# Attention 0 with values and score bias in f32r parts, probabilities turned twice, first shared rows loaded early and no barrier for TensorE behind it

## What was changed

- The values of attention 0 are kept as two f32r parts, the high one in partitions 0 to 63 and the low one in 64 to 127 of value_s. The probabilities are written twice side by side, so that their transpose holds them in both halves; ScalarE copies it out as f32r (pT_hi), and VectorE takes the rest (pT_lo). One tile is then one f32r product over 128 partitions and one over 64, in place of an fp32 product over 64.
- The score bias is kept as two f32r rows (partitions 0 and 32 of 33, the others zero) against a tile of ones.
- Fewer filler matmuls (keep_busy_early) in a step: 2 and 1 in place of 4 and 2.
- The split of weight piece 1 and the values' bias add stand behind the setup barrier.
- The turning of the quantised weights moves wholly to step 8, and so do the last copies and the product of the scales.
- The first shared rows of batch 0 are loaded when the last batch has been scored, and split by ScalarE and VectorE before the end of attention 0. TensorE, ScalarE and VectorE signal the barrier behind attention 0 without waiting at it; TensorE waits for what it reads, and VectorE waits for the barrier before it chooses the experts.

```diff
--- before.py
+++ after.py
@@ -129,6 +129,10 @@
         eng.drain().then_inc(sem(name), 1)
         eng.wait_ge(sem(name), engines)
 
+    def leave_phase(eng, name):
+
+        eng.drain().then_inc(sem(name), 1)
+
 
...
@@ -158,7 +162,10 @@
     ones_bf = keep("ones_bf", [P, P], BF16)
     before_bf = keep("before_bf", [P, P], BF16)
     ones_f = keep("ones_f", [P, P], F32)
+    ones_r = keep("ones_r", [33, P], F32R)
+    bias_col = keep("bias_col", [P, 5, KC], F32)
...
     end_tab = keep("end_tab", [1, E + 1], I32)
     quant_at = top[0]
     score_w1 = keep("score_w1", [P, KC, B * KV], F32)
-    score_b1 = keep("score_b1", [1, B * KV], F32)
+    score_b1 = keep("score_b1", [33, B * KV], F32R)
     value_o1 = keep("value_o1", [KV, B, C], F32)
...
     score_w = [keep("score_w0", [P, KC, B * KV], F32), score_w1]
-    score_b = [keep("score_b0", [1, B * KV], F32), score_b1]
-    value_o = [keep("value_o0", [KV, B, C], F32), value_o1]
+    score_b = [keep("score_b0", [33, B * KV], F32R), score_b1]
+    value_s = keep("value_s", [P, B, C], F32R)
     Wg_sb = keep("Wg_sb", [P, KC, E], F32)
...
+    pair_lo = nc.alloc_sbuf_tensor_at("pair_lo", [P, B // 2, C], F32R, offset=half_ring)
+    pair_hi = nc.alloc_sbuf_tensor_at("pair_hi", [P, B // 2, C], F32R, offset=half_ring + 4 * 1024)
...
     shifted = here("shifted", [P, TB, KV], F32)
     probs = shifted
     probsT = here("probsT", [KV, SEQ], F32)
+    pT_lo = here("pT_lo", [KV, SEQ], F32R)
+    pT_hi = nc.alloc_sbuf_tensor_at("pT_hi", [P, SEQ], F32R, offset=half_ring + 25 * 1024)
+    probs_twice = here("probs_twice", [P, TB, 2 * KV], F32)
     rows_all = here("rows_all", [P, TILES, C], F32)
...
         def place_values(n):
             sp.wait_ge(sem("values_dve"), n + 1)
             for odd in range(2):
-                sp.dma_start(value_o[n][:, :, :].rearrange("k (p o) c -> k p o c", o=2)[:, :, odd, :],
-                             value_pair[n][odd * KV:(odd + 1) * KV, :, :]).then_inc(sem(f"values_placed{n}"), 16)
+                for part in (((value_s[0:KV, :, :].bitcast(F32), pair_hi[:, :, :].bitcast(F32)), (value_s[KV:P, :, :].bitcast(F32), pair_lo[:, :, :].bitcast(F32))) if n == 0 else ((value_o1[:, :, :], value_pair[1]),)):
+                    sp.dma_start(part[0].rearrange("k (p o) c -> k p o c", o=2)[:, :, odd, :],
+                                 part[1][odd * KV:(odd + 1) * KV, :, :]).then_inc(sem(f"values_placed{n}"), 16)
+        end_phase(sp, "setup_done")
         place_values(0)
-        end_phase(sp, "setup_done")
         place_values(1)
-        sp.wait_ge(sem("zeros_made"), 1)
...
-        repeat(sp, B, store_rows)
+        def load_rows(i):
+            at_least(sp, "sx_lo", i)
+            sp.dma_start(sx[:, :, :].rearrange("p k n -> p (k n)"), rowsT_dram[ds(i * P, P), :]).then_inc(sem("sx_loaded"), 16)
+
+        store_rows(0)
+        with sp.Fori(1, B - 1) as i:
+            store_rows(i)
+        sp.wait_ge(sem("at_scored"), B)
+        sp.wait_ge(sem("rows_stored"), 16 * (B - 1))
+        load_rows(0)
+        store_rows(B - 1)
         sp.wait_ge(sem("rows_stored"), 16 * B)
         sp.wait_ge(sem("rows_zeroed"), 16)
         sp.wait_ge(sem("values_placed1"), 32)
         end_phase(sp, "attend0_done")
 
 
-        def load_rows(i):
-            at_least(sp, "sx_lo", i)
-            sp.dma_start(sx[:, :, :].rearrange("p k n -> p (k n)"), rowsT_dram[ds(i * P, P), :]).then_inc(sem("sx_loaded"), 16)
-        repeat(sp, EARLY + 1, load_rows)
+        load_rows(1)
+        with sp.Fori(2, EARLY + 1) as i:
+            load_rows(i)
         end_phase(sp, "shared_done", 4)
 
...
         shared_low(0, 0)
         load_piece(0, 2, 0, 1)
         rstd_of("ln0", 0, 0)
-        shared_low(1, 1)
         end_phase(pool, "setup_done")
 
...
+            if isinstance(f, int) and f == 0:
+                pool.wait_ge(sem("values_placed0"), 64)
...
             if isinstance(s, int) and s == -1:
+                shared_low(1, 1)
                 shared_low(2, 0)
-                pool.wait_ge(sem("piece_split"), 3)
-                pool.memset(zeros[:, :], 0.0).then_inc(sem("zeros_made"), 1)
...
         def bias_scores(n, bank):
-            product(ps[0:1, bank, :], [(bias_col[:, 3 * n, k:k + 1], keyT[n][:, k, :]) for k in range(KC)]).then_inc(sem("scores_ps"), 1)
+            product(ps[0:33, bank, :], [(bias_col[:, 3 * n, k:k + 1].to_broadcast([P, 33]), keyT[n][:, k, :]) for k in range(KC)]).then_inc(sem("scores_ps"), 1)
...
             def out_bank(b, half, odd):
-                apart(pe, ("at_pT", after(n, b + 1)),
+                apart(pe, *([("at_pT", after(n, b + 1))] if n == 1 else []),
                       (f"at_added{half}", after(n, b)))
-                if n == 0:
+                tiles = [(slice(j * P, (j + 1) * P), ps[:, 4 + half, (j % 2) * C:(j % 2 + 1) * C]) for j in range(2 * half, 2 * half + 2)]
+                if n == 1:
+                    value = value_o1[:, ds(b, 1), :].rearrange("p b c -> p (b c)")
+                    for tok, dst in tiles:
+                        ins = product(dst, [(probsT[:, tok], value)])
+                else:
                     at_least(pe, "rows_split", 2 * b + half + 1)
-                for j in range(2 * half, 2 * half + 2):
-                    tok = slice(j * P, (j + 1) * P)
-                    terms = []
-                    if n == 0:
+                    for tok, dst in tiles:
                         for k in range(KC):
                             hi, lo = x_part["hi"][:, k, tok], x_part["lo"][:, k, tok]
-                            terms += [(hi, WoT_hi[:, k, :]), (hi, WoT_lo[:, k, :]), (lo, WoT_hi[:, k, :])]
-                    value = value_o[n][:, ds(b, 1), :].rearrange("p b c -> p (b c)")
-                    ins = product(ps[:, 4 + half, (j % 2) * C:(j % 2 + 1) * C], terms + [(probsT[:, tok], value)])
+                            for n_term, (lhsT, rhs) in enumerate(((hi, WoT_hi), (hi, WoT_lo), (lo, WoT_hi))):
+                                pe.matmul(dst, lhsT, rhs[:, k, :], start=(tok.start == 2 * half * P and k == 0 and n_term == 0), stop=False)
+                    at_least(pe, "at_pT_lo", b + 1)
+                    for tok, dst in tiles:
+                        pe.matmul(dst, pT_hi[:, tok], value_s[:, b, :], start=False, stop=False)
+                        ins = pe.matmul(dst, pT_lo[:, tok], value_s[0:KV, b, :], start=False, stop=(tok.start != 2 * half * P))
                 ins.then_inc(sem(f"at_out{half}"), 1)
...
                 for j in range(TB):
-                    ins = pe.transpose(ps[0:KV, 3, j * P:(j + 1) * P], probs[:, j, :], ident[:, :])
+                    if n == 0:
+                        ins = pe.transpose(ps[:, 3, j * P:(j + 1) * P], probs_twice[:, j, :], ident[:, :])
+                    else:
+                        ins = pe.transpose(ps[0:KV, 3, j * P:(j + 1) * P], probs[:, j, :], ident[:, :])
...
-                    pe.wait_ge(sem("values_placed0"), 32)
+                    pe.wait_ge(sem("values_placed0"), 64)
                     pe.wait_ge(sem("values_dve"), 2)
-                if n == 0 and isinstance(s, int) and s >= B - 1:
-                    for u in ((0,), (1, 2))[s - B + 1]:
+                if n == 0 and isinstance(s, int) and s == B:
+                    for u in range(3):
                         turn_quantised(u)
                 if second:
                     pe.wait_ge(sem("turned_dve"), 3)
-                if n == 0 and (not isinstance(s, int) or s < B - 1):
-                    keep_busy_early(0, 4)
+                if n == 0 and s < B:
+                    keep_busy_early(0, 2)
...
                     at_least(pe, "at_shifted", after(n, f))
-                    pe.matmul(ps[:, 2, 0:TB * KV], ones_f[0:1, :], score_b[n][:, ds(f * KV, KV)].unsqueeze(1).to_broadcast([1, TB, KV]),
+                    pe.matmul(ps[:, 2, 0:TB * KV], ones_r[:, :], score_b[n][:, ds(f * KV, KV)].unsqueeze(1).to_broadcast([33, TB, KV]),
                               start=True, stop=False)
...
+                    pe.wait_ge(sem("values_dve"), 1)
                     by_ctx(raw["k1"], ctxT, 6).then_inc(sem("keys_ps"), 1)
...
-                    pe.wait_ge(sem("scores_act"), 3)
+                    pe.wait_ge(sem("turned_dve"), 4)
                 if n == 0 and has(h):
                     if isinstance(s, int) and s == B:
                         turn_quantised(3)
                     at_least(pe, "route_xT", h)
-                    keep_busy_early(6, 2 if not isinstance(s, int) or s < B - 1 else 6)
+                    keep_busy_early(6, 1 if s < B else 6)
                     at_least(pe, "ln1_done", h + 1)
...
                 if n == 0 and isinstance(s, int) and s == B:
                     turn_quantised(4)
+                    turn_quantised(5)
+                    pe.wait_ge(sem("down_diag"), 1)
+                    for k in range(KC):
```

(152 more changed lines are left out.)

## The program it belongs to

```python
x = x + _L0_xattn_ref(_layernorm(x), ctx_1024, Wq, bq, Wk, bk, Wv, bv, Wo, bo)   # x: (8, 512, 256), ctx: (8, 64, 256)
x = x + _L0_ffn_ref(_layernorm(x), w1s, w2s, w3s, W1, W2, W3, Wg)
x = x + _L1_xattn_ref(_layernorm(x), ctx_1024, ...)
x = x + _L1_ffn_ref(_layernorm(x), ...)                                         # quantised weights

def _L0_xattn_ref(x, content_embeddings, Wq, bq, Wk, bk, Wv, bv, Wo, bo):
    queries = x @ Wq.T + bq
    keys = content_embeddings @ Wk.T + bk
    values = content_embeddings @ Wv.T + bv
    scores = jnp.einsum('bqc,bkc->bqk', queries, keys) * scale
    attn = jax.nn.softmax(scores, axis=-1)
    out = x + jnp.einsum('bqk,bkc->bqc', attn, values)
    return out @ Wo.T + bo

def _L0_ffn_ref(x, w1s, w2s, w3s, W1, W2, W3, Wg):
    shared = geglu(xf, w1s, w2s, w3s)
    idx = jnp.argmax(xf @ Wg, axis=-1)      # one expert for each row
    ...
```

## Baseline

| | before |
|---|---|
| time, median of 3 runs (us) | 1086.73 (1081.69 to 1087.41) |
| profiled execution, its own time (us) | 1090.22 |
| span of the profile (us) | 1088.6 |
| TensorE busy, matmuls | 987.1 us (91%) |
| TensorE weight loads | 783.8 us (72%) |
| VectorE busy | 527.6 us (48%) |
| ScalarE busy | 403.1 us (37%) |
| GpSimd busy | 454.1 us (42%) |
| mean granted TensorE clock | 0.956 |
| TensorE, share of the chain that ended last | 77% |

### One profiled run, no edit

How to read it: one execution, slowest core, us unless ns; L and a number is a source line. 1 busy time by engine, 2 the same in 40 slices (tenths; PEclk the granted TensorE clock), 3 DMA queues, 4 the chain that set the end, 5 groups by cost and what they waited for, 6 DMA issues and landing times.

```text
span 1088.6 us, 18102 instructions
## 1 busy us (share of the span) xinstructions
PE 987.1 (91%) x5552; PEld 783.8 (72%) x5553; DVE 527.6 (48%) x1038; ACT 403.1 (37%) x674; POOL 454.1 (42%) x277
## 2 busy tenths in 40 slices
PE   6799987999999989999999999999999789877764
PEld 3567765788788877888888888888878667632233
DVE  2377851644834432233333323332245468839987
ACT  3333323232323322323232323232223257557585
POOL 3544430077700009270788582871078042115212
PEclk9999987899999998999999999999999979969999
DMA  9560001033300002240233323230022011100028
GB/s 307 165 221 22 38 39 59 25 121 145 116 19 19 19 5 75 89 144 25 67 140 123 128 67 106 97 108 27 20 88 72 1 39 59 59 0 0 1 29 126
DMA packets 49365, 81.95 MB, mean 75 GB/s; under 512 B 5553, under 2 KB 37297, under 8 KB 49329
## 3 DMA queue, kind: packets, MB, share of 16 engines
q0 software_dynamic: 14928, 43.52, 12.9%
q1 hardware_dynamic: 32192, 37.69, 10.6%
q10 hardware_dynamic: 2208, 0.28, 0.2%
HBM read 53.95 MB, written 26.48 MB: 74 GB/s over the span
## 4 chain that ended last, share of the span: by engine, by line
PE 77%; DVE 8%; issue 5%; ACT 5%; DMA 2%; POOL 1%; POOLq 0%; DVEq 0%; ACTq 0%; SPq 0%
PE ps L908 20%; PE ps L869 15%; PE ps L935 10%; PE ps L650 10%; PE ps L880 6%; PE ps L916 3%; PE ps L798 3%; PE ps L641 2%; PE ps L646 1%; PE ps L757 1%; DMA stage<-in_L_ffn_w1s_dram 1%; DVE s_lo L1553 1%; PE ps L923 1%; ACT h_all L1274 1%; ACT sx_hi L1180 1%
## 5 line engine op out<-in xcount | busy, mean ns | idle before, releaser
L473 POOL TENSOR_TENSOR ring<-stage,ones_f 128x2048 fp32r<-128x2048 f32 x27 | 97.8, 3623 | 228.9 <-DVEq L129 112.8
L869 PE MATMUL ps<-sx_hi,ring 128*128 128x512 f32 x512 | 172.4, 403 | 10.5 <-DVE sx_lo L1541 8.3
L908 PE MATMUL ps<-ring,x_hi 128*128 x624 | 179.2, 409 | 2.5 <-DVE x_lo L1577 2.5
L1567 DVE TENSOR_TENSOR hid<-ps,gelu 128x512 f32<-128x512 f32 x78 | 53.9, 692 | 164.8 <-ACT gelu L1200 164.8
L908 PEld LDWEIGHTS ps<-ring,x_hi 128*128 128x128 f32 x624 | 113.0, 191 | 25.2 <-issue 3.0
L475 POOL TENSOR_TENSOR ring<-stage,ring 128x2048 fp32r<-128x2048 f32 x27 | 125.2, 4636 | 2.1
L869 PEld LDWEIGHTS ps<-sx_hi,ring 128*128 128x128 f32 x512 | 98.7, 193 | 32.5 <-issue 8.5
L935 PE MATMUL ps<-ring,hT_hi 128*128 x624 | 116.8, 288 | 1.2 <-DVE hT_lo L1571 1.2
L1200 ACT ACTIVATE gelu<-ps 128x512 f32<-128x512 f32 x78 | 46.6, 598 | 175.9 <-PE ps L908 175.9
L869 PE MATMUL ps<-sx_lo,ring 128*128 128x512 f32 x256 | 102.8, 401 | 0.0
L1571 DVE TENSOR_TENSOR hT_lo<-ps,hT_hi 128x512 fp32r<-128x512 f32 x78 | 53.4, 686 | 95.2 <-ACT hT_hi L1205 95.2
(11 more groups left out here) (252 smaller groups left out, 1757.8 us busy)
## 6 DMA issues: line engine op xcount, KB each, us to landing
stage<-in_L_ffn_W_dram POOLq DMA_DIRECT2D x24, 1024.0 KB, 6.1
rows_dram<-zeros SPq DMA_DIRECT2D x1, 4992.0 KB, 16.8
xb<-rows_dram SPq DMA_DIRECT2D x39, 128.0 KB, 2.0
y_dram<-y_sb SPq DMA_DIRECT2D x39, 128.0 KB, 1.7
rowsT_dram<-xn2T SPq DMA_DIRECT2D x8, 512.0 KB, 2.6
sx<-rowsT_dram SPq DMA_DIRECT2D x8, 512.0 KB, 3.3
out_dram<-x_sb SPq DMA_DIRECT2D x7, 512.0 KB, 3.0
out_dram<-y_q POOLq DMA_DIRECT2D x7, 512.0 KB, 6.2
```

The source lines that it names most:

```text
L473: pool.tensor_tensor(out=hi, in0=stage[:, n, :], in1=ones_f[:, 0:1].to_broadcast([P, PIECE]), op=ALU.mult).then_inc(sem("hi_split"), 1)
L869: ins = pe.matmul(ps[:, 2 * q + m % 2, :], shared_piece(buf, q, part, k, m * P, P), xs[:, k, :], start=(k == 0 and part == 0 and xs is sx_ ...
L908: ins = pe.matmul(ps[:, 2 * half + u, :], xs[:, k, :], ring_flat[:, ds(w + at, HALF)], start=(k == 0 and xs is x_hi and part == 0), stop=( ...
L1567: dve.tensor_tensor(out=hid[half][:, :], in0=ps[:, 2 * half + 1, :], in1=gelu[half][:, :], op=ALU.mult).then_inc(sem(f"hid{half}"), 1)
```

## Measured

Run time went up by 1.2%.

The changed kernel takes 1100.49 us (median of 4 runs, 1098.10 to 1101.67) against 1087.07 us before: ratio 1.0116, 95% interval 1.0083 to 1.0148. It is slower by 1.2%, where 1068 us was forecast.

The account below looks back on a forecast made before the run. TensorE was taken as busiest in attention 0, with VectorE bounding steps 1 to 6. Gains of 4.5 + 3 + 6 + 6 = 19.5 us, less about 1 for a lower clock, gave 1068 us, range 1055 to 1079.

Parts of the forecast that it names:

- The setup barrier: Before attention 0: TensorE's 4.68 us wait for GpSimd's split of a weight piece goes, giving about 4.5 us.
- Steps -1 and 0: First batch steps of attention 0, where VectorE has room: less TensorE work gives about 3 us.
- Steps 1 to 6: Batch steps of attention 0: VectorE gains 1.1 us against 1.07 of room, so it bounds them near 13.8 us.
- the strongest way to the other side: TensorE idles 3 us in each of six steps, its clock falls towards 1.2 GHz, 1091 us; slower had chance 0.05.
- The price of the f32r values for TensorE: Value product of one token tile in attention 0: 0.25 us as f32r parts against 0.70 in fp32.
- The end: End of attention 0: some 6 us from the quantised-weights wait and lower clock, about 6 net from early shared rows.
- Behind attention 0: Rest of the kernel after attention 0: nothing changes, so the gain reaches the end.

## Looking back

### Why the prediction was wrong

The main cause of the slower time is the low part of the probabilities, pT_lo. TensorE needs it for the value product of each step, and VectorE's queue makes it only behind the statistics, a quantised chunk and the next statistics that follow TensorE's last product of the step before. That turned steps in which TensorE never waited (14.06 us each, four of the five 13.75) into a ring through both engines (18.03 us each), and TensorE ran it at a granted clock of 0.76 in place of 0.98. With the same operations in another order in VectorE's queue the kernel took 1080.4 us, without the low part and its product 1071.7 us, and with the values in fp32 1069.8 us, against 1100.5 us.

Step by step:

- The setup barrier, forecast to give 4.5 us: right. TensorE starts attention at 32.38 us in place of 37.18, 4.8 us earlier.
- Steps -1 and 0, forecast to give 3 us: wrong by its sign. From TensorE's start to the scores of batch 2 the time grew by 11.8 us. TensorE waits 6.10 us for the first pT_lo and 3.71 us for the second. VectorE had room over the stretch, but the wanted operation stood behind 5 us of quantising, 2 us of statistics and an operation on 4 columns that took 3.77 us, where the same one takes 0.17 elsewhere. That one stood beside the splitting of two weight pieces on GpSimd (8.97 us), one of which the change had moved out of the setup. The forecast counted this move as a gain at the barrier, and put its price behind it at nothing. It isn't all the low part's doing: with the values in fp32 the same stretch still grew by 3.3 us, there too with two operations of VectorE drawn out beside these splits (4.72 us for 0.53, 2.60 for 0.17). That VectorE was held up by GpSimd is inferred from the times; no run moved the splits.
- Steps 1 to 6, forecast to stay near 13.8 us as VectorE would bound them: the step that failed. VectorE's work per step was summed (1.1 us more against 1.07 us of room) as if only its amount counted. The amount was about right (0.95 us): the low part took 0.68 us, and the doubled multiply 0.69 in place of 0.42. But a new product of VectorE that TensorE waits for within the step counts by its place in the queue. VectorE was busy 52.28 of 82 us, less than the 65.97 before, and still nearly every step waited for it. With the quantising moved ahead of the add that waits for TensorE the kernel took 1089.9 us; with the low part at the head of the step as well, 1080.4 us. The Trainium skill, "TensorE: Matmul & The Clock Gate", says in its opening table that VectorE's queue is strictly first in, first out; the trace agrees: ScalarE's copy of the probabilities had ended at 94.61 us, and pT_lo ran at 98.09, when its turn came.
- The clock: TensorE running short of work, and its clock falling for that, was named as the strongest way to the other side, at 3 us a step and 1091 us in all, and slower had a chance of 0.05. The clock did fall, but the idle time came from the wait for pT_lo, which this way didn't have, and the time was 9.5 us beyond it. The granted clock has two levels here, 1.00 (2.4 GHz) and 0.50 (1.2 GHz); what lies between is a mean. It stood at 0.98 from 96.20 to 98.80 us, up to the end of a wait of 1.39 us, and at 0.50 from 99.80 to 105.00. At the lower level the 16 score records took 3.60 us where they take 1.93, and the eight turns for the router 1.71 against 0.87. The same page of the Trainium skill, in its section on a second failure mode, says that short idle spells between groups of matmuls can make the clock go back and forth; the trace goes back and forth like that, with waits of 1.4 to 3.7 us, but one step without any wait had a mean clock of 0.77 too (156.08 to 171.16), so the waits aren't shown to be all of it. As many fillers as before raised the clock to 0.83 without giving any time (1101.5 us).
- What the wait and the clock cost together: the way from the value product to the last product of the step took 11.6 us (78.97 to 90.58), most of it at the lower level, and 6.7 us at the full clock in the kernel with the quantising ahead (108.87 to 115.61). VectorE's part of the ring is 8.2 us (90.58 to 98.78). So an estimate from these numbers is 14.9 us for the ring at the full clock, about 1 us above the 14.06 of before. The step without a wait took 15.1 us at a clock of 0.77, also about 1 us above. With both, the other four steps took 17.1 to 19.5 us. So each alone is small, and the 4 us that a step grew come from the two together: at the lower level TensorE reaches its last product later, and VectorE's 8.2 us begin only there.
- The price of the f32r values for TensorE was mis-sized too. Forecast were 0.25 us a tile against 0.70. At the full clock two tiles took 1.07 us in the chain (175.67 to 176.74), since most of their products were 0.32 us apart, and not 0.12 as the row products beside them. In the kernel with fp32 values, where both tiles' value products stand together, these took 1.06 us for two tiles. From the first row product of a half to the router's product were 2.63 us with f32r values (112.98 to 115.61, quantising ahead) and 2.64 with fp32 values (75.64 to 78.28). So the f32r form saved no TensorE time at all against fp32 in the same order.
- The end, forecast to give 12 us (6 at step 7 and 6 net behind it): right. From the scores of batch 7 to the shared expert it fell from 47.3 to 33.5 us, 13.8 less. A wait of 3.47 us is new there: ScalarE waits 3.11 us for the load of the shared rows and casts them (to 194.20) before it copies the turned weights that TensorE waits for.
- Behind attention 0 nothing was forecast to change. The medians differ by 13.4 us and the starts of the shared expert by 13.0, but in the two profiled executions the rest took 891.9 us after and 897.0 before (891.4 to 895.0 in the profiles of the six edited kernels). With one profile of the kernel before, it stays open whether these 5 us are a gain of the change or that execution's own.

The sum of the parts, -4.8 + 11.8 + 19.8 - 13.8, is +13.0 us. What stays open is what lowers the clock, and how much time a full clock alone would give back: a kernel in which six fillers stood right before the wait took 1095.7 us at a clock of 0.83, which settles neither.

### What to carry to other kernels

When work moves from the busiest engine to another one, don't only sum the other engine's load: follow the new result from the operation that releases it, through everything that stands ahead of it in that engine's queue, to the wait for it, and see whether this closes a ring from step to step. If it does, put the new operation ahead of work that nobody waits for, and that work into the engine's own idle time (here 3 us before an add). Change the parts of a bundle one at a time: without the f32r values this one made the kernel 1.75% faster. And work that is moved out from behind a barrier has a price where it lands: look at what runs beside it there.

### What the runs showed of the hardware

- Products that alternate between 128 and 64 partitions follow each other slowly. In the changed kernel, at the full clock (timeline of weight loads, PEld, and matmuls, PE):

```profile
175.38 0.28 PE L764 MATMUL ps<-WoT_hi,xnT_lo 128*128 128x256 f32 x1
175.39 0.19 PEld L767 LDWEIGHTS ps<-value_s,pT_hi 128*128 128x128 f32 x1
175.50 0.28 PE L767 MATMUL ps<-value_s,pT_hi 128*128 128x256 f32 x1
175.71 0.18 PEld L768 LDWEIGHTS ps<-value_s,pT_lo 64*128 64x128 f32 x1
175.71 0.39 PE L768 MATMUL ps<-value_s,pT_lo 64*128 64x256 f32 x1
176.03 0.19 PEld L767 LDWEIGHTS ps<-value_s,pT_hi 128*128 128x128 f32 x1
176.03 0.39 PE L767 MATMUL ps<-value_s,pT_hi 128*128 128x256 f32 x1
```

  The load for a product over as many partitions as the one before starts about 0.11 us ahead of it; where the number changes, the load starts with the product, and the next product is 0.32 us away and not 0.12. The Trainium skill, "TensorE: Matmul & The Clock Gate", says in its section on what each phase is for that weight loads are pulled ahead of matmuls under way when their row groups don't conflict or when they go to the background weight buffer. The loads that start early are such loads ahead; no run here tells which of the two conditions failed where the number changes. With fp32 values over 64 partitions the order counts too: a half of twelve row products and two tiles' value products took 2.64 us with the value products together (75.64 to 78.28), and 3.06 us in the kernel before, where each tile's stood behind its own row products (106.14 to 109.20).
- A TensorE that is nearly always busy can run below the full clock. With fp32 values and fewer fillers it was busy 80.60 of 82 us at 0.90, and from 99.00 to 113.00 us busy throughout at 0.88; the kernel before, with more fillers, was busy all of 82 us at 0.98. The changed kernel was busy throughout from 156.08 to 171.16 us at 0.77.
- Operations of VectorE took much longer than elsewhere beside a long GpSimd operation: 3.77 us in place of 0.17 for one over 128x4 elements (52.31 to 56.08), beside a split of two weight pieces from 51.57 to 60.54. That the one held up the other is inferred from their times.
